# Placing a tile's last matrix work between the slots of the next tile

**Profiler page.** One profiled execution on the slowest core, in us unless ns is written; L12 is line 12 of the kernel. 1 busy time (PEld: TensorE's weight loads), 2 busy tenths in 40 slices (PEclk: granted clock), 3 DMA queues, 4 the chain that ended last, 5 costly groups with the idle time before them and its releaser, 6 DMA issues. The chain is left out here.

```text
span 300.8 us, 3610 instructions
## 1 busy us (share of the span) xinstructions
PE 219.0 (73%) x1220; PEld 176.5 (59%) x1220; DVE 156.3 (52%) x281; ACT 144.5 (48%) x281; POOL 158.7 (53%) x162
## 2 busy tenths in 40 slices
PE   0300177797779779797687977977797897977894
PEld 0300155575659567475587764756695774756793
DVE  7674247875350556964432477853514469653202
ACT  1000067898320656796412756984306567964100
POOL 5777778777777777777777777775000000000000
PEclk9955558999999799999999799999998999999999
DMA  6850000061000000270000000520000002600000
GB/s 225 333 168 7 6 8 5 7 166 25 7 9 7 7 5 9 94 93 8 10 7 7 8 7 5 145 45 5 0 2 1 1 2 87 87 0 2 0 2 0
DMA packets 16595, 12.11 MB, mean 40 GB/s; under 512 B 11873, under 2 KB 15265, under 8 KB 16450
## 3 DMA queue, kind: packets, MB, share of 16 engines
q1 hardware_dynamic: 11154, 9.92, 11.7%
q0 software_dynamic: 4992, 1.29, 4.2%
q10 hardware_dynamic: 432, 0.68, 0.7%
HBM read 9.25 MB, written 2.62 MB: 39 GB/s over the span
## 5 line engine op out<-in xcount | busy, mean ns | idle before, releaser
L248 POOL DMA_INDIRECT emb<-in_tbl,idx x156 | 157.5, 1010 | 48.8 <-issue 47.3
L444 DVE TENSOR_TENSOR sq_lo<-squares,sq_hi 128x512 fp32r<-128x512 f32 x96 | 65.5, 689 | 31.3 <-ACT sq_hi L283 20.5
L280 ACT ACTIVATE squares<-ring 128x512 f32<-128x512 f32 x96 | 58.6, 610 | 31.3 <-PE ring L583 31.1
L283 ACT ACTIVATE sq_hi<-ring 128x512 fp32r<-128x512 f32 x96 | 58.6, 611 | 0.0
L583 PE MATMUL ring<-xt,sel 96*128 96x512 f32 (+1 forms) x96 | 42.5, 450 | 9.9 <-DVE xt L428 4.0
L599 PE MATMUL acc<-sq_lo,w_hi 128*128 128x512 f32 x96 | 40.6, 423 | 4.1 <-DVE sq_lo L444 3.9
L596 PE MATMUL acc<-sq_hi,w_hi 128*128 128x512 f32 x96 | 41.5, 432 | 0.0
L597 PE MATMUL acc<-sq_hi,w_lo 128*128 128x512 f32 x96 | 39.9, 416 | 0.0
L639 PE MATMUL pair<-gs,w_sb 128*128 128x128 f32 x312 | 35.9, 276 | 2.3 <-ACT gs L300 2.3
L639 PEld LDWEIGHTS pair<-gs,w_sb 128*128 128x128 f32 x312 | 35.1, 192 | 3.3 <-ACT gs L300 2.3
L264 ACT CAST xt<-ring 64x512 fp32r<-64x512 f32 x8 | 4.3, 578 | 62.9 <-PE ring L554 62.9
(11 more groups left out here) (71 smaller groups left out, 236.4 us busy)
## 6 DMA issues: line engine op xcount, KB each, us to landing
spill<-gparts SPq DMA_DIRECT2D x4, 640.0 KB, 2.9
xdiag<-spill SPq DMA_DIRECT2D x32, 80.0 KB
emb<-in_tbl,idx POOLq DMA_INDIRECT x156, 2.3
w_sb<-in_w SPq DMA_DIRECT2D x1, 2496.0 KB, 9.2
wt_sb<-in_wt SPq DMA_DIRECT2D x2, 512.0 KB, 10.4
gs<-in_w_pairs SPq DMA_DIRECT2D x2, 448.0 KB, 5.1
gs<-in_sel ACTq DMA_DIRECT2D x1, 384.0 KB, 4.7
gs<-in_inc ACTq DMA_DIRECT2D x1, 213.0 KB, 5.9
```

The costliest lines, as they stand in the source:

```text
L248: pool.indirect_dma_start(out=emb[:, t, f * D:(f + 1) * D], out_offset=None, in_=tables[f], in_offset=bass.IndirectOffsetOnAxis(ap=idx[:, ...
L280: nc.scalar.activation(squares[:, g % NP, :], ring[:, q % RING, :], ACT.Square).then_inc(squared, 1)
L283: nc.scalar.activation(sq_hi[:, g % NS, :], ring[:, q % RING, :], ACT.Square).then_inc(sum_read, 1)
L444: nc.vector.tensor_tensor(sq_lo[:, g % NS, :], squares[:, g % NP, :], sq_hi[:, g % NS, :].bitcast(F32), ALU.subtract).then_inc(lo_ready, 1)
```

**Starting point.**

| what | value |
|---|---|
| time of the profiled execution | 302.57 us, span 300.8 us |
| TensorE / VectorE / ScalarE / GpSimd busy | 219.0 / 156.3 / 144.5 / 158.7 us |
| 96 low parts on VectorE, each | 689 ns |
| 192 squares on ScalarE, each | 610 ns |
| stretch 95 to 143 us (slots of tile 1): TensorE busy, granted clock | 39.9 us, 0.96 |
| stretch 143 to 158 us (G and z2 of tile 1): TensorE busy, granted clock | 12.0 us, 1.00 |
| stretch 270 to 301 us (G, z2, MLP of tile 3): TensorE busy | 23.4 us |

**Task.**

```python
e = jnp.stack([tbl_f[ids[:, f]] for f in range(39)], axis=1)     # B=512, 39 fields, 16 numbers each
x1 = jnp.einsum('bid,bjd,ijh->bhd', e, e, W0.reshape(39, 39, 128))
x2 = jnp.einsum('bid,bjd,ijh->bhd', e, x1, W1.reshape(39, 128, 128))
z = jnp.sum(jnp.concatenate([x1, x2], axis=1), axis=-1)          # 512 x 256
h = jnp.concatenate([z, dense_ctx], axis=1)
h = jnp.maximum(h @ W_top1 + b_top1, 0.0)
h = jnp.maximum(h @ W_top2 + b_top2, 0.0)
y = h @ W_top3
```

**Patch.** The turns of x1 leave the ring and share the two `pair` banks with G. For tiles 1 and 2, the turns of the later blocks and all of G go into slots 0 to 9 of the next tile; for tiles 0 to 2, z2 goes into slots 9 to 15 and the MLP into slots 17 to 22 of the next tile. G of tile 0 and everything of tile 3 stay behind their own slots. From tile 1 on, the next tile's stage 0 is split by VectorE in slots 15 to 18 and turned in slots 19 and 20, and the sums run two ahead over the tile's edge. VectorE's splits are cut into steps, one per slot.

```diff
+STAGE1_AT, STAGE2_AT, NEXT_AT = 8, 14, 21
-X_SIDE, G_SIDE, Z2_SIDE, H1_SIDE, H2_SIDE, Y_SIDE = 0, 2, 18, 19, 20, 21
+X_SIDE = (0, 3, 8, 13)
+G_SIDE = ((1, 2, 4, 5), (6, 7, 9, 10), (11, 12, 14, 15), (16, 17, 18, 19))
+Z2_SIDE, H1_SIDE, H2_SIDE, Y_SIDE = 20, 21, 22, 23
+G_BEFORE = {0: (0, 0), 2: (0, 3), 3: (1, 1), 4: (1, 2), 5: (2, 0), 7: (2, 3), 8: (3, 1), 9: (3, 3)}
+G_BEHIND = {0: (0, 1), 1: (0, 2), 2: (1, 0), 4: (1, 3), 5: (2, 1), 6: (2, 2), 7: (3, 0), 8: (3, 2)}
+Z2_AT = {9: (0, 3), 10: (3, 9), 11: (9, 15), 12: (15, 21), 13: (21, 27), 14: (27, 33), 15: (33, 39)}
         def x1_bank(b):
-            return pair[:, X_SIDE + n, :] if n < 2 else ring[:, n - 2, :]
+            return pair[:, X_SIDE[n] % 2, :]
 # VectorE
                 for s in range(SLOTS):
-                    if s + 1 < SLOTS:
+                    if s + 1 < SLOTS or 0 < t < TILES - 1:
                         low(first + s + 1)
+                    if t > 1:
+                        if s in (1, 6):
+                            turned_lo(c + (1, 3)[s // 6])
+                        if s == 4:
+                            turned_lo(c + 2)
+                        if s in G_BEFORE and G_BEFORE[s][1] % 2 == 0:
+                            copy_g(c + G_BEFORE[s][0], G_BEFORE[s][1])
+                        if s in G_BEHIND and G_BEHIND[s][1] % 2 == 0:
+                            copy_g(c + G_BEHIND[s][0], G_BEHIND[s][1])
+                    if s in (2, 3, 4):
+                        split_stage1(t, s - 2)
...
+                    if t > 0:
+                        if s == 16:
+                            copy_z(t - 1)
+                        if s == 19:
+                            relu1(t - 1)
+                        if s == 21:
+                            relu2(t - 1)
+                        if s == 22:
+                            copy_y(t - 1)
+                    if 0 < t < TILES - 1:
+                        if s in (15, 16, 17, 18):
+                            split_stage0(t + 1, s - 15)
+                        if s == NEXT_AT - AHEAD:
+                            read_stage0(t + 1, 0)
+                        if s == NEXT_AT - AHEAD + 1:
+                            read_stage0(t + 1, 1)
 # TensorE
                 for s in range(SLOTS):
-                    if s + AHEAD < SLOTS:
+                    if s + AHEAD < SLOTS or 0 < t < TILES - 1:
                         pair_sums(first + s + AHEAD)
...
-                    if s == 19:
+                    if 0 < t < TILES - 1:
+                        if s == NEXT_AT - AHEAD:
+                            turn_stage0(t + 1, 0)
+                        if s == NEXT_AT - AHEAD + 1:
+                            turn_stage0(t + 1, 1)
+                    if t > 1:
+                        if s in (1, 6):
+                            turn_xk(c + (1, 3)[s // 6])
+                        if s in G_BEFORE:
+                            make_g(c + G_BEFORE[s][0], G_BEFORE[s][1])
+                    if t > 0:
+                        if s in (17, 18):
+                            hidden1(t - 1, 2 * s - 34)
+                            hidden1(t - 1, 2 * s - 33)
...
+                    layer1(first + s)
+                    if t > 1:
+                        if s == 3:
+                            turn_xk(c + 2)
+                        if s in G_BEHIND:
+                            make_g(c + G_BEHIND[s][0], G_BEHIND[s][1])
+                    if t > 0:
+                        if s in Z2_AT:
+                            make_z2(t - 1, *Z2_AT[s])
+                        if s == 20:
+                            hidden2(t - 1, 0)
+                    if s == 22:
                         turn_xk(b)
-                    if s == 21:
-                        turn_xk(b + 1)
-                    if s == 22:
-                        make_g(b, 0)
-                    if s == 23:
-                        for k in (1, 2, 3):
-                            make_g(b, k)
...
+                if t in (0, TILES - 1):
+                    for n in range(BLOCKS):
+                        make_g(b + n, 0)
+                        make_g(b + n, 1)
+                        if n + 1 < BLOCKS:
+                            turn_xk(b + n + 1)
+                        make_g(b + n, 2)
+                        make_g(b + n, 3)
                 if t == 0:
-                    pe.wait_ge(w1_in, 16)
-                    pe.wait_ge(mlp_in, 7 * 16)
-                make_z2(t)
+                    turn_stage0(1, 0)
+                    turn_stage0(1, 1)
+                    pair_sums(SLOTS)
+                    pair_sums(SLOTS + 1)
+            make_z2(TILES - 1, 0, M)
```

More of the change, by code:

```diff
@@ L46 @@
 NP, NS = 3, 4
-ENTRIES = SLOTS + 4
-STAGE1_AT, STAGE2_AT = 8, 14
 TURNED = 4
@@ L60, in chunk_of, with ring_order @@
     return CHUNKS_A + (s - SLOTS_A) % 2, (s - SLOTS_A) // 2
+def ring_order():
+    order = [("turn", 0, 0), ("turn", 0, 1)]
+    for t in range(TILES):
+        for s in range(SLOTS):
+            order.append(("sum", SLOTS * t + s))
+            if s == STAGE1_AT - 1:
+                order.append(("turn", t, 2))
+            if s == STAGE2_AT - 1:
+                order.append(("turn", t, 3))
+            if t + 1 < TILES:
+                if t > 0 and s == NEXT_AT:
+                    order.append(("turn", t + 1, 0))
+                if t > 0 and s == NEXT_AT + 1:
+                    order.append(("turn", t + 1, 1))
+                if t == 0 and s == SLOTS - 1:
+                    order += [("turn", t + 1, 0), ("turn", t + 1, 1)]
+    return order
+STAGE1_AT, STAGE2_AT, NEXT_AT = 8, 14, 21
+RING_ORDER = ring_order()
+ENTRY = {use: q for q, use in enumerate(RING_ORDER)}
 def sum_entry(g):
-    t, s = divmod(g, SLOTS)
-    return ENTRIES * t + 2 + s + (s >= STAGE1_AT) + (s >= STAGE2_AT)
+    return ENTRY["sum", g]
 def turn_entry(t, i):
-    return ENTRIES * t + (0, 1, 2 + STAGE1_AT, 3 + STAGE2_AT)[i]
+    return ENTRY["turn", t, i]
 def last_slot(b):
@@ L171, in build @@
         g_ready = sem("g_ready")
-        g_by_act = sem("g_by_act")
-        g_by_dve = sem("g_by_dve")
+        g_odd = sem("g_odd")
+        g_even = sem("g_even")
         z2_ready = sem("z2_ready")
@@ L300, in copy_g, with rest_of_g @@
                 nc.scalar.copy(gs[:, :, at:at + SG],
-                               g_bank(b, k).rearrange("h (e i) -> h i e", e=SG)).then_inc(g_by_act, 1)
-            for t in range(TILES):
[L304 to L308, removed]
+                               g_bank(b, k).rearrange("h (e i) -> h i e", e=SG)).then_inc(g_odd, 1)
+            def rest_of_g(b):
+                copy_xk(b + 3)
+                for n in range(BLOCKS):
+                    copy_g(b + n, 1)
+                    if n + 1 < BLOCKS:
+                        turned_hi(b + n + 1)
+                    copy_g(b + n, 3)
+            read_stage0(0, 0)
+            read_stage0(0, 1)
+            square(0)
+            square(1)
+            for t in range(TILES):
+                first, b, c = SLOTS * t, BLOCKS * t, BLOCKS * (t - 1)
                 for s in range(SLOTS):
-                    if s + AHEAD < SLOTS:
+                    if s + AHEAD < SLOTS or 0 < t < TILES - 1:
                         square(first + s + AHEAD)
-                    if s == 5:
+                    if s == STAGE1_AT - 1 - AHEAD:
                         read_late(t, 2)
-                    if s == 11:
+                    if s == STAGE2_AT - 1 - AHEAD:
                         read_late(t, 3)
+                    if 0 < t < TILES - 1:
[4 more added lines that the diff above has]
+                    if t > 1:
+                        if s == 0:
+                            copy_xk(c + 3)
+                        if s == 1:
+                            turned_hi(c + 1)
+                        if s == 6:
+                            turned_hi(c + 3)
+                        if s in G_BEFORE and G_BEFORE[s][1] % 2 == 1:
+                            copy_g(c + G_BEFORE[s][0], G_BEFORE[s][1])
+                        if s == 3:
+                            turned_hi(c + 2)
+                        if s in G_BEHIND and G_BEHIND[s][1] % 2 == 1:
+                            copy_g(c + G_BEHIND[s][0], G_BEHIND[s][1])
                     if s == 18:
@@ L318, in _ @@
                     if s == 20:
+                        copy_xk(b + 1)
+                    if s == 22:
+                        copy_xk(b + 2)
                         turned_hi(b)
[L320 to L332, removed]
+                if t in (0, TILES - 1):
+                    rest_of_g(b)
+                if t == 0:
+                    read_stage0(1, 0)
+                    read_stage0(1, 1)
+                    square(SLOTS)
+                    square(SLOTS + 1)
         @block.vector
@@ L385, in split_stage1 @@
-            def split_stage1(t):
+                if i == 0:
+                    dve.wait_ge(rows0[t], 16 * N0)
+                    if t == 0:
+                        dve.wait_ge(edges_set, 1)
```

(246 more changed lines are left out.)

29 lines of the change are left out of this document (2 added, 27 removed).

**After the run.** Change in run time: -1.7%.

The changed kernel takes 296.44 us (median of four runs, 296.11 to 297.36) against 302.0 us of the kernel before in the same comparison: ratio 0.9832, 95% interval 0.9802 to 0.9861. The profiled span falls from 300.8 to 294.3 us, by 6.5.

A forecast was written before the change was run, and what follows sets the result against it. It took TensorE's program order and the gathers to bound the kernel where the change acts. From 302.4, minus 8 for the earlier last slot, plus 3 for the tail, it forecast about 297 us, 287 to 304 in 8 of 10 cases.

The forecast's parts named there:

- About 50 us leave the edges: Edges of tiles 1-2 and 2-3 close, 21.5 us without a slot at the first; tile 1 starts some 8 us earlier.
- Most of it comes back inside the slots, 54 us for a tile with G, z2 and MLP in it: In nearly full TensorE slots, z2's 9.0 us and some 10 us of G and turns return; 54 us per tile against 64.
- VectorE must wait some 14 us in slot 15 of tile 1: VectorE meets the split of tile 2's fields at about 124; they land near 138.4, with all later slots held behind it.
- Tile 1 gains nothing by its early start, and the edge of tiles 1 and 2 gives little: At tile 1, the wait for gathers takes the early start; tile 2 begins its slots near 155 instead of 165.
- The last slot ends 8 us earlier, the tail grows by 3 us: Two tiles of 54 us bring the last slot to about 263, some 8 us earlier; the tail grows some 3 us.
- both causes: In the tail, all of tile 3's G follows its slots and turns share G's banks; together some 3 us.

**Why the prediction was right, and where its terms were off.**

An edge is the stretch between one tile's last slot and the next one's first; G are the products of the turned x1 with the spread embeddings, z2 the 39 pairs of matmuls behind them. The forecast was 297 us, faster by a modest amount because most of what leaves the edges comes back; 296.44 us was measured, against 302.0 before. The main cause of the gain is the edge of tiles 2 and 3: with this edge alone put back as it was, the kernel took 306.4 us, 10.0 us more, and was 1.65% slower than the kernel before. So the rest of the change, taken alone, loses time; the tail behind the last slots, 5.7 us longer, is a part of that. The main cause that the gain is no larger is one wait in VectorE's order: 18.7 us in slot 15 of tile 1, for the embedding rows of tile 2 that GpSimd gathers. With half of the gathers left out it vanished and the kernel took 278.42 us, while the kernel before, with the same gathers left out, stayed at 300.86 against 300.91. That the time came within 1 us of the forecast is in part luck: two terms missed by 4.2 and 2.7 us in opposite directions (last point).

Point by point:

- *About 50 us leave the edges.* The two traces show 9.3 us at the start of tile 1 and 22.8 and 22.9 us at the edges, 55.0 in all. The edges were taken a little short, at 21.5 us each.
- *Most of it comes back inside the slots, 54 us for a tile with G, z2 and MLP in it.* Tiles 2 and 3 take 52.7 us each, with TensorE busy 49.6 of them. The mechanism holds: TensorE's busy time in the slots grew by 14 us (from 35.4 to 49.6) and the slots by 11.2, so only some 3 us of the moved matmuls fell into idle time.
- *VectorE must wait some 14 us in slot 15 of tile 1.* The mechanism holds, the size was off: 18.7 us. The fields came near the time worked out (the split began at 137.5, against 138.4), but tile 1 reached the slot at 118.8 rather than 124: from its first low part it took 26.6 us there, where the forecast had left some 30. That this goes with the MLP, which no longer stands in these slots, is only argued. The start of tile 2's slots was still met (154.2, against 155), since a longer wait behind an earlier arrival ends at the same gather.
- *Tile 1 gains nothing by its early start, and the edge of tiles 1 and 2 gives little.* In three traces with this wait tile 1's first low part came at 92.2, 93.7 and 95.2 us, and the split that waits for the gathers at 137.5, 138.3 and 139.0: the wait takes up most of an earlier start. (So the 9.3 us of the start are the best of these.) No run put the start alone back. With the edge of tiles 1 and 2 put back as it was, the kernel took 295.75 us, no different from 296.44. With half of the gathers left out as well, putting it back cost 12.3 us (290.71 against 278.42). So the placing is worth its price when the rows are there in time, and the gathers take its worth away.
- *The last slot ends 8 us earlier, the tail grows by 3 us.* Here two terms were mis-sized, and that they partly cancel is luck. The last layer-1 matmul ends 12.2 us earlier (259.6 against 271.8), 2.6 us of it because tiles 2 and 3 take 52.7 rather than 54 us. The tail grew by 5.7 us (34.7 against 29.0). With the last tile's turns put into two free banks, one block ahead of G, the kernel took 293.83 us, and the stretch from the last layer-1 matmul to z2 fell from 15.9 to 13.0 us: a chain of turn, split and G over two shared banks took 3.9 us a block, against 3.1 in that run. The other 2.8 us go with a block of G that stood between the slots before and now follows them (3.1 us a block); no run put it back. The forecast had named both causes and priced them too low.

The Trainium skill, in the opening table of the page "TensorE: Matmul & The Clock Gate", calls the instruction queues of VectorE, ScalarE and GpSimd strictly first-in, first-out. The trace agrees: a low part whose squares were finished at 120.3 started at 137.9, right behind the split that waited for the gathers.

**What to carry to other kernels.**

Before work is moved ahead into an engine's order, ask for each moved instruction when its input comes: one that meets a slow producer holds everything behind it, here 18.7 us of VectorE and with it the 16.7 us that TensorE stood. Price moved work at its full time where the engine that takes it is already nearly full, and count the gain as only the waits that close. What is placed for the middle of a loop also changes its last round, where no next tile's work is left to overlap: with the last turns in banks of their own, the way to z2 was about 3 us shorter.

**What the runs showed of the hardware.**

The long wait also slowed TensorE afterwards. In the 18.7 us of VectorE's wait, of which TensorE stood 16.7, TensorE's granted clock was 0.73 on average. Behind the wait it was 0.50, the low level of 1.2 GHz, until about 144.6, and 1.00, 2.4 GHz, from there on (0.79 over these 16.7 us); matmuls of one kind step by 0.42 us at first (141.17 to 141.59 from one pair to the next) and by 0.22 us from 144.6 on. The Trainium skill, in "TensorE: Matmul & The Clock Gate", "Part 1: The HAM clock gate", names these two levels and says that TensorE is throttled by default and released by activity; the trace agrees. What it cost is an estimate: the 5.3 us of matmuls at the low level would have taken about half at the steps of 0.22 us, so some 2.5 us. The time from the split in slot 15 to tile 2's first low part, 16.6 us here and 16.0 with half of the gathers left out and so without the wait (120.7 to 136.7), hides it, as TensorE had only 77 matmuls left to start there, against 101.

The gathers set a pace that the other engines change little. Their issue takes 0.94 us each in the median with 0.3 us between them, in both kernels. During VectorE's wait none took longer (0.944 on average); in the slots of tile 2 of the changed kernel, with VectorE at work, the average was 1.05, and the last gather starts at 209.9 rather than 207.1. What lengthens single ones no run isolated. A kernel that becomes faster around them meets them at the next tile: with the edge of tiles 1 and 2 taken back, VectorE waited 5.8 us for tile 3's fields, where the changed kernel came to this split only at 190.9 and did not wait.
